# Gated attention and FFN: half-precision parts for all products, and DMA transposes in place of TensorE's

**Trace summary.** The page is one execution under the profiler, slowest core; times in us unless marked ns, Lnnn a source line. Parts: engine busy times, 40 slices in busy tenths (PEclk is TensorE's granted clock), DMA queues, the critical chain, the costliest instruction groups (busy, mean ns, idle before and its releaser), DMA issues. The chain is left out here.

```text
span 1455.0 us, 19963 instructions
## 1 busy us (share of the span) xinstructions
PE 1411.8 (97%) x6702; PEld 866.9 (60%) x6702; DVE 1138.2 (78%) x1927; ACT 1103.9 (76%) x2007; POOL 510.0 (35%) x654
## 2 busy tenths in 40 slices
PE   4899999999999999999999999999999999999994
PEld 4555666565666656666665666656666665666652
DVE  7976887868778696877869788696877869688685
ACT  4677787778878777887777778777878777778765
POOL 1121433324343342434324243332433324243333
PEclk9999999999999999999999999999999999999997
DMA  4001011010100111020010100101020010101001
GB/s 132 1 1 44 16 41 47 23 51 30 59 15 23 51 37 52 15 69 20 22 52 29 58 16 22 59 30 51 22 66 15 23 51 30 58 15 45 15 23 65
DMA packets 32164, 54.31 MB, mean 37 GB/s; under 512 B 6319, under 2 KB 6842, under 8 KB 32062
## 3 DMA queue, kind: packets, MB, share of 16 engines
q1 hardware_dynamic: 27630, 51.69, 10.6%
q10 hardware_dynamic: 4432, 1.34, 0.4%
HBM read 36.24 MB, written 16.78 MB: 36 GB/s over the span
## 5 line engine op out<-in xcount | busy, mean ns | idle before, releaser
L350 PE MATMUL ring<-x,w_gu 128*128 128x512 f16 x2816 | 744.7, 382 | 4.7 <-DVE ring L1350 3.9
L894 ACT ACTIVATE ring<-ring,ratio 128x512 f32<-128x512 f32 x528 | 348.8, 666 | 199.0 <-PE ring L350 194.9
L1350 DVE TENSOR_SCALAR ring<-ring,ratio 128x512 f32<-128x512 f32 x528 | 393.7, 754 | 91.4 <-PE ring L350 84.0
L350 PEld LDWEIGHTS ring<-x,w_gu 128*128 128x128 f16 x2816 | 217.2, 98 | 329.3 <-issue 119.8
L1714 POOL CAST h_hi<-h 128x512 fp32r<-128x512 f32 x176 | 114.5, 650 | 802.7 <-DVE h L1371 802.7
L375 PE MATMUL y<-h_hi,wd 128*128 128x512 f32 x704 | 365.6, 519 | 3.1 <-POOL h_lo L1716 3.1
L916 ACT ACTIVATE y<-y,ratio_d 128x512 f32<-128x512 f32 x480 | 303.8, 663 | 7.1 <-PE y L376 5.4
L376 PE MATMUL y<-h_lo,wd 128*128 128x512 f32 x704 | 278.5, 396 | 0.0
L1716 POOL TENSOR_TENSOR h_lo<-h,h_hi 128x512 fp32r<-128x512 f32 x176 | 225.8, 1283 | 14.1
L375 PEld LDWEIGHTS y<-h_hi,wd 128*128 128x128 f32 x704 | 133.6, 190 | 69.1 <-POOL h_lo L1716 3.7
L1359 DVE SCALAR_TENSOR_TENSOR th<-th,ring 128x512 f32<-128x512 f32 x176 | 119.9, 681 | 47.0 <-ACT th L905 47.0
(11 more groups left out here) (132 smaller groups left out, 1692.7 us busy)
## 6 DMA issues: line engine op xcount, KB each, us to landing
fin<-in_L_attn_x_dram SPq DMA_DIRECT2D x64, 256.0 KB, 2.9
out_dram<-fin SPq DMA_DIRECT2D x64, 256.0 KB, 2.1
xn<-in_L_attn_x_dram SPq DMA_DIRECT2D x15, 1024.0 KB, 5.7
xn<-in_L_attn_x_dram SPq DMA_DIRECT2D x4, 256.0 KB, 5.6
att<-in_L_attn_Wo_dram SPq DMA_DIRECT2D x1, 1024.0 KB, 9.4
fin<-_ffn_gate_up_packed_dram ACTq DMA_DIRECT2D x2, 352.0 KB, 5.0
fin<-n_L_ffn_down_packed_dram ACTq DMA_DIRECT2D x1, 352.0 KB, 10.4
bias<-in_L_attn_bo_dram SPq DMA_DIRECT2D x1, 256.0 KB, 9.9
```

Of the source, the lines that this page charges most:

```text
L350: last = nc.tensor.matmul(bank[:, :], w_gu[:, k, o:o + P], x16[:, parity, part, k, :], start=(k == 0 and part == 0), stop=(part == 1), ski ...
L894: nc.scalar.activation(bank[:, :], bank[:, :], ACT.Copy, scale=ratio[:, G % STEPS, k:k + 1])\
L1350: nc.vector.tensor_scalar(bank[:, :], bank[:, :], ratio[:, n, k:k + 1], None, ALU.mult)\
```

**Old kernel.**

| | before |
|---|---|
| median of 3 runs | 1456.99 us |
| the profiled execution's own time | 1456.77 us |
| its span | 1455.0 us |
| TensorE (PE) busy | 1411.8 us, 97% |
| VectorE (DVE) busy | 1138.2 us, 78% |
| ScalarE (ACT) busy | 1103.9 us, 76% |
| GpSimd (POOL) busy | 510.0 us, 35% |
| granted TensorE clock, share of full | 0.992 |
| turns of x on TensorE in the batches, L466 | 240 |
| turns of the probabilities on TensorE, L460 | 160 |
| fp32r products: down L375 and L376, V, G and SA L441, first SA L311 | 1408, 768, 480, 180, 12 |

**Task.**

```python
xn = layernorm(x)
# attention
state, action = xn @ Ws, xn @ Wa                      # 512 -> 64 each
q = state @ action.T / 8, causal mask
out = softmax(q) @ xn
s = out @ Wo.T + bo
# FFN, weights dequantized from 4 bits
gate, up = split(xn @ w_gu.T)                         # 512 -> 2 * 1408
y = (silu(gate) * up) @ w_down.T                      # 1408 -> 512
g = silu(y / sqrt(mean(y * y) + 1e-6))
return x + s * g
```

**Modification.** The parts of Wo, Ws, Wa, of V, of the probabilities, of the hidden values and the down weights are held in float16 instead of fp32r. So that they fit its range, factors of the weights are worked out at the start and taken out again later. The parts of x that V and SA read are the same float16 parts that the FFN reads. The turns T and F on TensorE are gone: ScalarE and VectorE make the parts of x from the normalized x in its token layout, GpSimd makes those of the probabilities, and the DMA queue of SyncE turns both. The lists of calls stay in their order without T and F; for x, `x_high` and `x_low` stand where the readings of T stood.

```diff
-AUX_LATER = [("V", 0), ("V", 1), ("E", 0), ("V", 2), ("E", 1), ("F", 0), ("V", 3), ("G", 0), ("F", 1), ("E", 2), ("G", 1),
-             ("F", 2), ("E", 3), ("G", 2), ("T", 0), ("F", 3), ("T", 1), ("G", 3), ("T", 2), ("T", 3), ("SA", 0)]
+AUX_LATER = [("V", 0), ("V", 1), ("E", 0), ("V", 2), ("E", 1), ("V", 3), ("G", 0), ("E", 2), ("G", 1), ("E", 3), ("G", 2),
+             ("G", 3), ("SA", 0)]
...
-        wd = sb("wd", [P, STEPS, HID], F32R)
+        wd = sb("wd", [P, STEPS, HID], F16)
...
-        pt_hi = sb("pt_hi", [P, SEQ], F32R)
-        pt_lo = sb("pt_lo", [P, SEQ], F32R)
+        x_parts = sb("x_parts", [P, TT, 2, HID], F16)
+        p_parts = sb("p_parts", [P, 2, 2 * SEQ], F16)
+        pt = sb("pt", [P, 2, 2 * SEQ], F16)
...
-        h_hi = sb("h_hi", [P, 3, SEQ], F32R)
-        h_lo = sb("h_lo", [P, 3, SEQ], F32R)
+        h_hi = sb("h_hi", [P, 3, SEQ], F16)
+        h_lo = sb("h_lo", [P, 3, SEQ], F16)
...  (SyncE)
+                def turn_x(t):
+
+                    if not more:
+                        return
+                    G = STEPS * b - 1
+                    if t == 0 and G >= 0:
+                        sp.wait_ge(gate_done[G % 2], 4 * (G // 2) + 4)
+                        sp.wait_ge(up_done[G % 2], 4 * (G // 2) + 4)
+                        sp.wait_ge(ready["V"], 4 * b)
+                    sp.wait_ge(xlo_done, 4 * b + t + 1)
+                    dst = x16[:, 1 - par, :, :, t * P:(t + 1) * P].rearrange("p a k n -> p (a k) n")
+                    sp.dma_start_transpose(dst, x_parts[:, t, :, :].rearrange("p a h -> p (a h)"))\
+                      .then_inc(x_turned[t], 16)
+
+                def turn_p(n):
+                    cols = (n + 1) * P
+                    sp.wait_ge(plo_done, 4 * b + n + 1)
+                    wait(sp, ready["G"], 4 * b + n - 1)
+                    dst = pt[:, n % 2, 0:2 * cols].rearrange("p (m i) -> p m i", i=P)
+                    sp.dma_start_transpose(dst, p_parts[:, n % 2, 0:2 * cols]).then_inc(p_turned[n % 2], 16)
...
+                load_next()
+                load_x(0)
+                load_x(1)
+                turn_p(0)
+                turn_p(1)
+                turn_p(2)
+                store(0)
+                load_x(2)
+                store(1)
+                load_x(3)
+                turn_p(3)
+                turn_x(0)
+                turn_x(1)
+                store(2)
+                turn_x(2)
+                turn_x(3)
+                store(3)
...  (TensorE)
                         if kind == "SA":
-                            pe.wait_ge(xtlo_done, 4 * (b + 1) + TT)
-                            pe.wait_ge(xtback_done, 4 * (b + 1) + TT)
+                            for t in range(TT):
+                                pe.wait_ge(x_turned[t], 16 * (b + 1))
                         if kind == "G":
-                            pe.wait_ge(ptlo_done, 4 * b + n + 1)
+                            pe.wait_ge(p_turned[n % 2], 16 * (2 * b + n // 2 + 1))
...  (ScalarE)
+                def x_high(t):
+
+                    if not more:
+                        return
+                    act.wait_ge(xn_done, 4 * (b + 1) + t + 1)
+                    wait(act, x_turned[t], 16 * b)
+                    nc.scalar.activation(x_parts[:, t, 0, :], xn[:, t, :], ACT.Copy, scale=XSCALE).then_inc(xhi_done, 1)
...  (VectorE)
+                def x_low(t):
+                    if not more:
+                        return
+                    dve.wait_ge(xhi_done, 4 * b + t + 1)
+                    nc.vector.scalar_tensor_tensor(x_parts[:, t, 1, :], xn[:, t, :], XSCALE, x_parts[:, t, 0, :],
+                                                   ALU.mult, ALU.subtract).then_inc(xlo_done, 1)
...  (VectorE, list of a batch)
                 gate_product(9)
-                aux_read(19)
+                x_low(3)
                 gated(3)
                 hidden(9)
...  (GpSimd)
+                def prob_parts(n):
+
+                    cols = (n + 1) * P
+                    src, dst = prob[:, n % 2, 0:cols], p_parts[:, n % 2, :]
+                    pool.wait_ge(exp_done, 4 * b + n + 1)
+                    wait(pool, p_turned[n % 2], 16 * (2 * b + n // 2))
+                    nc.gpsimd.tensor_copy(dst[:, 0:cols], src).then_inc(phi_done, 1)
+                    pool.wait_ge(phi_done, 4 * b + n + 1)
+                    nc.gpsimd.tensor_tensor(dst[:, cols:2 * cols], src, dst[:, 0:cols], ALU.subtract)\
+                        .then_inc(plo_done, 1)
...  (GpSimd, list of a batch)
                 hidden_parts(1)
+                prob_parts(0)
                 rms(0)
...
                 hidden_parts(2)
+                prob_parts(1)
...
                 hidden_parts(4)
+                prob_parts(2)
                 hidden_parts(5)
                 add_x(1)
                 hidden_parts(6)
+                prob_parts(3)
```

More of the change, by code:

```diff
@@ L1 @@
+import math
 from contextlib import ExitStack
@@ L36, in gated_attention_ffn @@
     XSCALE = 1024.0
+    W_NORM = 2.0 ** -30
+    V_SCALE = 2.0 ** -14
+    H_BOUND = 2.0 ** 8
+    P_LOG = 14.0 * math.log(2.0)
+    TINY = 1e-30
     VALUE = 16384.0
@@ L79, in gated_attention_ffn @@
         const = sb("const", [P, 4, TT], F32)
+        ones = sb("ones", [P, P], F32)
+        w_square = sb("w_square", [P, 2], F32)
+        w_sum = sb("w_sum", [P, 2], F32)
+        w_scale = sb("w_scale", [P, 2], F32)
+        unscale = sb("unscale", [P, 1], F32)
+        q_scale = sb("q_scale", [P, 1], F32)
+        q_minus = sb("q_minus", [P, 1], F32)
+        s_square = sb("s_square", [P, 2 * STEPS, KT], F32)
+        s_max = sb("s_max", [P, 1], F32)
+        s_top = sb("s_top", [1, 1], F32)
+        s_bound = sb("s_bound", [P, 1], F32)
+        h_scale = sb("h_scale", [P, 1], F32)
+        sc_y = sb("sc_y", [P, KT], F32)
+        r2s = sb("r2s", [P, TT], F32)
         CONSTS = (-0.5, LN_EPS, 4.0 / HID, 4.0 * RMS_EPS)
         xn = sb("xn", [P, TT, HID], F32)
-        xt_hi = sb("xt_hi", [P, KT, SEQ], F32R)
-        xt_lo = sb("xt_lo", [P, KT, SEQ], F32R)
         x16 = sb("x16", [P, 2, 2, KT, SEQ], F16)
@@ L135, in gated_attention_ffn @@
         raw_d = x16_1[0:STEPS, 2 * INNER:2 * INNER + HID]
-        wsa32 = prob[:, 0, :].rearrange("p (k r) -> p k r", k=KT)
+        wsa32, wsa_scaled = (prob[:, n, :].rearrange("p (k r) -> p k r", k=KT) for n in range(2))
         d_wsa, d_scales, d_gu, d_wo, d_down, d_bo = (
@@ L144, in gated_attention_ffn @@
         scale_fill, scale_done = sem("scale_fill"), sem("scale_done")
+        square_done, sum_done, w_sum_done, w_scale_done, attn_scale = (
+            sem(n) for n in ("square_done", "sum_done", "w_sum_done", "w_scale_done", "attn_scale"))
+        s_link, s_turned, s_top_done, s_spread = (sem(n) for n in ("s_link", "s_turned", "s_top_done", "s_spread"))
         wsa_split, wsa_done = sem("wsa_split"), sem("wsa_done")
@@ L162, in gated_attention_ffn @@
         y_back = sem("y_back")
-        ready = {k: sem(f"{k}_ready") for k in ("SA", "V", "E", "F", "G", "T")}
+        ready = {k: sem(f"{k}_ready") for k in ("SA", "V", "E", "G", "T")}
         action_twice = sem("action_twice")
[L165 to L171, removed]
+        sa_hi, sa_lo, vhi_done, vlo_done, max_done, nb_done, exp_done, phi_done, plo_done, rinv_done, att_done = (
+            sem(n) for n in ("sa_hi", "sa_lo", "vhi_done", "vlo_done", "max_done", "nb_done", "exp_done", "phi_done",
+                             "plo_done", "rinv_done", "att_done"))
+        xthi_done, xtlo_done = sem("xthi_done"), sem("xtlo_done")
+        xhi_done, xlo_done = sem("xhi_done"), sem("xlo_done")
+        x_turned = [sem(f"x_turned{t}") for t in range(TT)]
+        p_turned = [sem(f"p_turned{n}") for n in range(2)]
+        sq_done, msq_done, r2_done, r2s_done, ytanh_done, fa_done, fb_done, add_done = (
+            sem(n) for n in ("sq_done", "msq_done", "r2_done", "r2s_done", "ytanh_done", "fa_done", "fb_done", "add_done"))
         xr_loaded = [sem(f"xr_loaded{n}") for n in range(2)]
@@ L194, in aux_slot @@
             slot = aux_list(b)[index]
-            return None if slot[0] in ("SA", "T") and not more else slot
+            return None if slot[0] == "SA" and not more else slot
         def h_slot(G):
@@ L224, in iteration, with load_next @@
             def iteration(b, par, work, prev, more):
[L225 to L242, removed]
+                def load_next():
+                    if more:
+                        if is_first(b):
+                            sp.wait_ge(ready["T"], KT)
+                        else:
+                            sp.wait_ge(xlo_done, 4 * b)
+                        sp.dma_start(xn[:, :, :], x_v[b + 1]).then_inc(xin_loaded, 16)
@@ new lines, in turn_p @@
+                def turn_p(n):
[4 more added lines that the diff above has]
+                    sp.dma_start_transpose(dst, p_parts[:, n % 2, 0:2 * cols]).then_inc(p_turned[n % 2], 16)
+                if not work:
+                    for t in range(TT + 1):
```

(126 more changed lines are left out.)

271 lines of the change are left out of this document (114 added, 157 removed).

**Predicted.** The prediction took TensorE to bound the kernel, busy 1411.8 us of 1455.0. It summed 1457 - 90 + 52 + 10 to about 1429 us and predicted 1425, between 1380 and 1500.

**Effect.** The edit cost 3.2% of the run time.

The changed kernel takes 1503.78 us (median of 4 runs, 1499.99 to 1510.55); the kernel before 1457.32 us on the same chip. The ratio is 1.0324 with a 95% interval of 1.0287 to 1.0362: 3% slower. The profiled execution has a span of 1500.9 us, after 1455.0.

The account below looks back on a forecast made before the run.

Parts of the forecast that it names:

- This term: At 15 batch ends SA waits for the last turning transfer of x, estimated to land in 4 to 5 us: some 3.5 each, 52 us.
- Removed in all: 90 us, all of it on the path.: On TensorE: turns taken off and products made half-precision save 90 us, all of it on the path.
- 44 us of turns: On TensorE: 240 turns of x and 160 of the probabilities leave, at 0.11 us each, 44 us.
- 46 us by shorter products: On TensorE: 2848 products of down projection, V, G and SA become half-precision, at 0.016 us each 46 us.
- The 10 us for the turned probabilities: At G: the chain from exponentials by GpSimd and a transfer is mostly hidden; 10 us added for G(2) and G(3).
- The start stays about as long: At the kernel's start, before the batches: about the same length as before, no time added.
- a turning transfer takes 8 us or more: At 15 SA ends (120 us), also G(2) and G(3): kernel ends near 1500 us; chance of slower 0.27.

**Why the prediction was wrong.**

The forecast was 1425 us, a gain of 2% (its sum gave 1429; for the other 4 it gave no reason); measured were 1503.8 us, a loss of 3.2%. Below, SA stands for the products of state and action, TensorE's last work in a batch, which need the turned x of the next batch.

- **Main cause of the loss.** TensorE stands still before SA, at each of 15 batch ends, until the last transfer that turns x has landed, and at seven of them its clock has then fallen. With SA reading parts that were already there (those of the current batch in place of the next), and no other change, the kernel took 1440.8 us, 62.9 less than the changed kernel and 1.1% less than the kernel before; with the x parts made a few us earlier and everything computed it took 1439.2. Without this wait the change is a gain.
- **This term was forecast, but too small.** 52 us stood in the sum. The wait itself was about rightly sized (47.6 us in the profile, 3.2 each after 3.5 forecast), but by two errors that cancel: the landing took 3.2 us and not 4 to 5, and nothing of it was covered. Missing was the clock. After the wait the granted clock is 0.50, 1.2 GHz, and SA's products follow each other every 0.43 us instead of 0.216; such batches take up to 2.5 us more (91.1 us after 88.6), some 13 us in all. The Trainium skill, "TensorE: Matmul & The Clock Gate", section "HAM oscillation — how this bites in real kernels", describes waits for DMA data that let TensorE's clock fall, so that the next block of products starts slow. The trace agrees at seven of the fifteen waits, with up to 5.1 us for SA's twelve products; at the other eight they took 2.6.
- **The step that failed: "Removed in all: 90 us, all of it on the path."** The work taken off TensorE, 44 us of turns and 46 us by shorter products, was counted in full because the engine is busy 97%. With SA's wait taken away, 16.2 us of the 90 remained, so this step, together with what GpSimd's new work and the start cost (below), accounts for 74 of the 75 us between the sum and the measured time; the wait for x adds 11, and 10 that were added for another wait did not come. The turns had stood where the next gate or up product waits for its bank to be rescaled: four turns between a down and a gate product shortened that stretch only from 0.87 to 0.71 us when they left. Putting 41 us of meaningless turns back at the old places, in the kernel without SA's wait, cost only 11.5 us. The shorter half-precision products did better, but not in full: alone, with x and the probabilities turned on TensorE as before, they made the kernel 1429.5 us, a gain of 27.5 where 46 were counted; a batch became 1.99 us shorter of 2.9, and the start longer. The 46 us themselves hold: the forecast's own rounded readings, 0.23 less 0.217 us a product, would give 37, but in the traces the products follow each other every 0.2325 and 0.216 us.
- **GpSimd's new work wasn't priced.** Making the parts of the probabilities fell to GpSimd, and two waits of TensorE came up once per batch, 0.6 and 0.5 us each (9.6 and 6.9 us in all); with the half-precision products alone neither is there. For the first the cause is shown: the first parts of probabilities stood ahead of the first rms step (the mean of the squares of y) in GpSimd's list, ScalarE's tanh and VectorE's product behind it came late, and the up product up(3, 0) with them. Exchanging the two calls, in the kernel without SA's wait and with the idle turns, took it from 1452.4 to 1440.5 us. For the other, of the gate product gate(9, 0) for VectorE's reading of a bank into the hidden values, the cause is read from the traces alone: a VectorE operation just ahead takes 1.64 us instead of 0.68 beside GpSimd's subtraction of the probabilities (below). In the two kernels with idle turns that operation takes 0.68 us again and the wait is as long; there another operation ahead of the hidden values falls beside the same subtraction and takes 1.5 us.
- **The 10 us for the turned probabilities did not come.** The products that read them (G) wait for their transfer only once, 2.5 us in the first batch; the transfers land in 2.7 us behind other products.
- **"The start stays about as long" missed too.** The first SA inside the batches is read at 137.4 us after 126.5. At the beginning TensorE waits 12.1 us for the sum of squares of Wo, which comes ahead of the first turns, where it waited 8.0 us for x before; the kernel with the half-precision products alone has this wait too and reads SA 3.3 us late. In the first batch the wait for x adds 3.0, and SA at the lower clock 1.7. The rest of the 10.9 is not told apart.
- Of the routes by which the change was said to lose, the one named was that a turning transfer takes 8 us or more, which gave 1500 us. The time came near that by accident: the transfer takes 3.2 us, and the loss came from 3.2 us waits, the clock, and a gain that was counted too high.

What stays open: how the other gate and up waits, about 2 us per batch even with idle turns in place, divide between the shorter products and the changed order on VectorE. No run separates them, and none joins the earlier x parts with the exchanged calls on GpSimd. The fastest kernel of this case is the one with the half-precision products alone, 1429.5 us.

**What to carry to other kernels.**

A busy engine is not proof that its work is the bound: ask of each call to be removed what the next call waits for, because in a hand-set order a cheap filler can be covering that wait. When a transform moves from an engine to a DMA, move its producers ahead by the landing time (here 3.2 us) in every engine's list; with "the order as it was" the landing is paid in full at each hand-over, and a lower clock can come after it. New work on a lightly loaded engine still goes into its queue, so look at what stands behind it.

**What the runs showed of the hardware.**

A turning transfer of 128 x 1024 half-precision values, from SBUF to SBUF, lands in 3.2 us in the median, against 3.0 for a plain load of the same 256 KB from the device's memory. With the turning transfers the packets of a run grew from 32,164 to 138,529, and those under 512 bytes from 6,319 to 112,687.

VectorE and GpSimd slowed each other. After the change, VectorE's timeline and GpSimd's:

```profile
738.85 0.82 DVE L1481 SCALAR_TENSOR_TENSOR x_parts<-xn,x_parts 128x512 f16<-128x512 f32 x1
739.60 1.64 DVE L1511 SCALAR_TENSOR_TENSOR fin<-fin 128x512 f32<-128x512 f32 x1
741.16 0.74 DVE L1429 SCALAR_TENSOR_TENSOR h<-ring,sc_h,th 128x512 f32<-128x512 f32 x1
```

```profile
739.21 1.48 POOL L1783 TENSOR_TENSOR p_parts<-prob,p_parts 128x512 f16<-128x512 f32 x1
```

In the kernel before, the operation that takes 1.64 us here (min/median/max in ns):

```profile
L1449 DVE SCALAR_TENSOR_TENSOR fin<-fin x64: 681/684/693, 161.0 to 1451.0; 128x512 f32<-128x512 f32 x64
```

With the half-precision products alone it takes at most 0.69 us too; here it begins beside GpSimd's subtraction and ends 0.55 us after it, in 14 batches alike. In the kernel with the idle turns the order of the two differs, and the making of an x part is the slow one:

```profile
715.55 1.54 DVE L1491 SCALAR_TENSOR_TENSOR x_parts<-xn,x_parts 128x512 f16<-128x512 f32 x1
717.01 0.68 DVE L1521 SCALAR_TENSOR_TENSOR fin<-fin 128x512 f32<-128x512 f32 x1
```

GpSimd's subtraction starts first there, at 715.38, and takes 1.16 us; it takes 1.48 above, where it starts behind VectorE's operation on an x part (739.21 after 738.85). The Trainium skill, "SBUF — State Buffer", section "SBUF: two separate sides", says that a GpSimd operation that reads SBUF and a VectorE operation with two SBUF inputs take a shared pair of ports by an exclusive lock, and that the later one waits in full. The trace agrees in the main: the later operation ends 0.55 us after the earlier one, where it needs 0.68 alone.
